# Graph network, layer 0: bond rows spread by matmuls over 128 rows, two supers' bonds in one transfer, near indices in one byte

## The chip, the cores and the metric

One Trainium2 chip, one core. The time is device microseconds of one execution. The kernel before took 1929.51 us (median of three runs, 1928.19 to 1930.03).

## The reference

Two layers of message passing over a graph with 3125 nodes (32 features) and 100,000 edges sorted by target node (16 bond features each):

```
edge_mats   = (bond @ kernel + bias).reshape(E, 32, 32)
transformed = einsum('eij,ej->ei', edge_mats, x[dst])
x = layernorm(x + segment_sum(transformed, src))              # layer 0

m = relu(concat([x[src], bond]) @ W1.T + b1)
z = segment_mean(m, dst)
x = layernorm(x + relu(z @ W2.T + b2))                        # layer 1
```

The change concerns only the messages of layer 0, `transformed`.

## The kernel before, in words

The program runs five parts one after the other: a prologue (to about 86 us), the message stage (to about 509 us), the sum by source, the hidden stage of layer 1, the sum by target. Each is a block with one stream per engine; a block begins when all engines have ended the one before.

**The messages.** The prologue computes for each node `n` and bond feature `b` the row `kernel[b] @ x[n]` (17 rows of 32 per node, the 17th for the bias) and stores them in `edge_table` in DRAM. As the edges are sorted by target, 125 edges in a row (a *piece*) touch few nodes: 256 rows of that table (15 nodes) hold all that a piece needs, split over two *chunks* of 128 rows. A message is then a sum over those rows, with the edge's bond feature as the weight where the row belongs to the edge's node, else zero. A *super* is 1000 edges, 8 pieces; there are 100. For each super `s` and each of the two chunks `c`:

- *spread* (TensorE, L876 to L882): a matmul with a 0/1 matrix copies each bond feature to the rows of its number, into PSUM. Features are kept as a high and a low part that add up exactly: 32 rows, and a row of ones for the bias, 33. The super's two groups of 500 edges lie at rows 0 to 32 and 64 to 96 of `bonds`, one matmul each.
- *product* (VectorE, L825): 1000 columns, the spread value where `near` (the edge's node, counted from the piece's first) equals the row's node, else 0.
- *turn* (TensorE, L884 to L891): table rows times product, eight matmuls of 125 columns, four side by side in groups of 32 columns of the array, summed over both chunks. The trace counts 16 for them.
- After both chunks: ScalarE copies the result (L842), TensorE transposes it (*send*, L893 to L899), ScalarE copies the messages (L847).

TensorE's order in super `s` (L901): spread of chunk 0, turn of super `s-1` chunk 0, spread of chunk 1, send of `s-2`, turn of `s-1` chunk 1.

**What feeds it.** SP loads, for two supers at a time, the bonds (L805, two transfers, one for each row group) and `near` (L806, one row of DRAM sent to 128 partitions), and half of the table rows (L790); ScalarE issues the other half between its copies, three supers ahead. `bonds` and `near` have two pairs of slots, `table_rows` four slots.

**The chunk of bond rows.** The high and low parts of the first eight supers are made in the prologue. Those of the others are made on the way, four supers at a time, 23 times (GpSimd, L932 to L946): GpSimd loads a chunk (L934), ScalarE makes the high part when it comes to the second super of four (L856), GpSimd subtracts (L939), stores both parts to `bond_parts_dram` (L943), waits for their landing and loads the next. SP waits for a chunk's landing before it loads the bonds of its supers (L799).

Lines that the change touches: the tables in DRAM (L115), `near_16` and its eight subtractions on VectorE (L173, L373), the constant loads (L247), the store of the indices (L282), `near` and `bonds` (L746, L748), `edges` (L795), `spread` (L876), TensorE's waits (L902, L915) and GpSimd's clearing (L925).

Of the kernel before, what the change touches and what calls it, by code (L numbers as in the profile page):

```python
# [25 lines left out]
I16 = mybir.dt.int16  # L26
I32 = mybir.dt.int32
# [33 lines left out]
def first_use(s):  # L61

    return isinstance(s, int) and s == 0
# [16 lines left out]
def gnn_program(nc, x, src_rows, dst_rows, src_cols, dst_cols, bond_rows, edge_kernel, edge_bias, w1_node, w1_edge,  # L80
# [21 lines left out]
    ROWS_DST, ROWS_DST_NEAR, ROWS_SRC = range(3)  # L102
# [12 lines left out]
    row_table = nc.dram_tensor("row_table", (3, E), I16, kind="Internal").ap()  # L115
# [50 lines left out]
    with ExitStack() as ctx:  # L166
# [6 lines left out]
        near_16 = sb(ctx, "near_16", [PREP, PER * GROUP], I16)  # L173
# [73 lines left out]
        consts += [(spread_close_f[at:at + BOND, :, :], spread_close[0:BOND]) for at in range(0, 128, BOND) if at % 64 < SPLIT * BOND]  # L247
        consts += [(spread_close_f[at:at + 1, :, :], spread_close[BOND:ROW]) for at in (SPLIT * BOND, 64 + SPLIT * BOND)]
        consts += [(spread_bond_f[at:at + BOND, :, :], spread_bond) for at in BONDS_AT[:SPLIT]]

        with nc.Block() as block:
            @block.sync
            def _(sp):
# [28 lines left out]
                sp.dma_start(by_prep(row_table[ROWS_DST_NEAR, :]), near_16[:, :]).then_inc(rows_stored, 16)  # L282
# [56 lines left out]
            def _(dve):  # L339
# [31 lines left out]
                for p in range(PREP_PIECES):  # L371
                    at = slice(p * PIECE, (p + 1) * PIECE)
                    step(v.tensor_scalar(near_16[:, at], rows_f[:, 0, at], piece_low[:, p:p + 1], None, ALU.subtract))  # L373
# [310 lines left out]
    def message_stage():  # L684
# [54 lines left out]
        HALF_ROWS = 64  # L739
        BOND_ROWS = SPLIT * BOND + 1  # L740
# [5 lines left out]
        near = sb(ctx, name("near"), [128, TABLE_SLOTS, SUPER], I16)  # L746
        PAIR_SLOTS = TABLE_SLOTS // 2
        bonds = sb(ctx, name("bonds"), [128, PAIR_SLOTS, 2, GROUP], F32R)  # L748
# [44 lines left out]
        def sync_close(sp):  # L793
            def edges(s, pair):

                start = s * SUPER if isinstance(s, int) else sp.snap(s * SUPER)
                if not early(s, EARLY_SUPERS) and pair == 0:
                    sp.wait_ge(chunk_stored, s * (32 // CHUNK_SUPERS) - 32 * (EARLY_SUPERS // CHUNK_SUPERS - 1))
                    sp.sem_inc(slot_free, 1)  # L799
                if not early(s, TABLE_SLOTS):  # L800
                    sp.wait_ge(product_done, s * CLOSE_CHUNKS - (TABLE_SLOTS - 2) * CLOSE_CHUNKS)
                    sp.sem_inc(slot_free, 1)
                parts = bond_parts_dram[:, bass.ds(start, 2 * SUPER)].rearrange("b (s k e) -> b k s e", s=2, k=SUPER_GROUPS)
                for k in range(SUPER_GROUPS):
                    sp.dma_start(bonds[k * HALF_ROWS:k * HALF_ROWS + SPLIT * BOND, pair, :, :].bitcast(F32), parts[:, k, :, :]).then_inc(bond_loaded[pair], 16)  # L805
                sp.dma_start(near[:, pair * 2:pair * 2 + 2, :], row_table[ROWS_DST_NEAR:ROWS_DST_NEAR + 1, bass.ds(start, 2 * SUPER)].partition_broadcast(128)  # L806
                             ).then_inc(index_loaded[pair], 16)

            def body(s, slot):
                if slot % 2 == 0:  # L810
                    edges(s, slot // 2)
                if not early(s, TABLE_SLOTS):
                    sp.wait_ge(turned_done, s * CLOSE_CHUNKS - (TABLE_SLOTS - 1) * CLOSE_CHUNKS)
                    sp.sem_inc(slot_free, 1)
                load_rows(sp, mybir.EngineType.SP, s, slot, SYNC_PIECES)

            fourfold_loop(sp, body, first=EARLY_SUPERS // TABLE_SLOTS)
# [57 lines left out]
        def tensor_close(pe):  # L875
            def spread(s, slot, c):  # L876

                for k in range(SUPER_GROUPS):
                    rows = slice(k * HALF_ROWS, k * HALF_ROWS + BOND_ROWS)
                    last = nc.tensor.matmul(spread_ps[:, SUPER_GROUPS * c + k, 0:GROUP], spread_close_sb[rows, c, :], bonds[rows, slot // 2, slot % 2, :],  # L880
                                            start=True, stop=True)
                last.then_inc(spread_done, 1)  # L882
# [18 lines left out]
            def body(s, slot):  # L901
                pe.wait_ge(bond_loaded[slot // 2], rounds(s, slot) * 16 * SUPER_GROUPS)  # L902
                for c in range(CLOSE_CHUNKS):
                    if not early(s, 1):
                        pe.wait_ge(product_done, s * CLOSE_CHUNKS - CLOSE_CHUNKS + c + 1)
                    spread(s, slot, c)
                    if c == 1 and not early(s, 2):
                        send(s - 2, slot)
                    if not early(s, 1):
                        before = (slot - 1) % TABLE_SLOTS  # L910
                        if c == 0:
                            pe.wait_ge(table_loaded[before], rounds(s - 1, before) * 16 * PIECES)
                        turn(s - 1, before, c)

            pe.wait_ge(ones_set, SUPER_GROUPS)  # L915
# [9 lines left out]
        def pool_close(pool):  # L925
            for k in range(SUPER_GROUPS):
                at = k * HALF_ROWS + SPLIT * BOND
                nc.gpsimd.memset(bonds[at:at + 1, :, :, :].bitcast(F32), 1.0).then_inc(ones_set, 1)
# [877 lines left out]
```

## Time and profile before

| | |
|---|---|
| median of three runs | 1929.51 us |
| profiled execution, its own time | 1931.87 us |
| its span, first to last instruction | 1930.3 us |
| prologue, message stage | 0 to 86, 86 to 509 us |
| sum by source, hidden stage, sum by target | 512 to 1105, 1105 to 1800, 1800 to 1930 us |
| busy over the span: PE, DVE, ACT, POOL | 1736.0, 1407.5, 1111.9, 611.2 us |

Times are microseconds from the span's start, "mean ns" is of one instruction. PE is TensorE's matmuls, PEld its weight loads, DVE VectorE, ACT ScalarE, POOL GpSimd, SPq and ACTq the DMA issues of SP and ScalarE. A busy PE is not a PE at its peak: the ends of matmuls are modelled. PEclk is the granted clock as a share of 2.4 GHz.

### The profile page before, as it was taken

The page shows a single profiled execution, that of the slowest core. Times are in us where ns is not written, and L with a number is a line of the kernel's source. Part 1 is how long each engine was busy: PE and PEld are TensorE (multiplying, and loading weights), DVE is VectorE, ACT ScalarE, POOL GpSimd, SP SyncE. Part 2 cuts the span into 40 slices and gives each one's busy share as a digit, 9 for nine tenths or more (in the row PEclk, how much of TensorE's full clock was granted, in tenths as well). Part 3 has the DMA queues.
Part 4 walks back from the last instruction along what each step waited for, and adds up shares of the span by engine and source line. Part 5 has one row for each costly group of instructions (what it writes and reads, how often), then busy time and mean ns, then how long its engine had stood idle before and what let it go on. Part 6 is the DMA issues. An engine that isn't in the chain of part 4 may idle for free. (4 is left out here: it accounts for less than half of the span.)

```text
span 1930.3 us, 39962 instructions
## 1 busy us (share of the span) xinstructions
PE 1736.0 (90%) x11550; PEld 1347.2 (70%) x11551; DVE 1407.5 (73%) x1644; ACT 1111.9 (58%) x1632; POOL 611.2 (32%) x513
## 2 busy tenths in 40 slices
PE   4099999999799999999999959999999999999674
PEld 3055555555599999999999946666666666666564
DVE  3156666666699999999999656777777767766784
ACT  4022222221399999999999725665666666665561
POOL 1011111111000000000000058888888888887000
PEclk9999999999999999999999969999999999999655
DMA  8588888888100000000000034444444434443000
GB/s 213 143 207 202 200 203 205 204 204 202 40 1 0 0 0 0 0 0 0 0 0 0 1 80 91 98 100 90 96 95 92 99 92 98 92 93 73 1 0 9
DMA packets 201681, 160.48 MB, mean 83 GB/s; under 512 B 156483, under 2 KB 179637, under 8 KB 201518
## 3 DMA queue, kind: packets, MB, share of 16 engines
q1 hardware_dynamic: 113838, 112.19, 22.6%
q0 software_dynamic: 26928, 27.77, 7.8%
q10 hardware_dynamic: 60880, 20.10, 4.7%
q8 instruction: 16, 0.26, 0.1%
q14 instruction: 19, 0.16, 0.0%
HBM read 137.27 MB, written 22.19 MB: 83 GB/s over the span
## 5 line engine op out<-in xcount | busy, mean ns | idle before, releaser
L1136 PE MATMUL src_sums_ps<-src_place,src_masked 125*128 125x400 f32 x3200 | 582.6, 344 | 5.7 <-DVE src_place L1097 5.7
L1136 PEld LDWEIGHTS src_sums_ps<-src_place,src_masked 125*128 125x128 f32 x3200 | 582.2, 188 | 6.5 <-DVE src_masked L1090 6.4
L1380 POOL DMA_INDIRECT node_rows_m<-hidden_table,src_id_m x400 | 524.8, 1312 | 122.1 <-issue 117.2
L1401 DVE TENSOR_SCALAR pick_m<-index_m,node_id 128x1000 fp32r<-128x1000 int16 x550 | 422.9, 820 | 188.7 <-PE gather_ps_m L1532 176.8
L1532 PE MATMUL gather_ps_m<-pick_m,pair_parts 128*128 128x500 f32 x1300 | 395.5, 420 | 9.6 <-DVE pick_m L1401 9.6
L825 DVE SCALAR_TENSOR_TENSOR product_m<-near_m,close_node,spread_ps_m 128x1000 f32<-128x1000 int16 x200 | 250.9, 1255 | 180.4 <-PE spread_ps_m L880 178.6
L1058 ACT ACTIVATE src_place<-node_iota,src_quarter_col 125x800 fp32r<-125x800 int16 x300 | 287.7, 959 | 52.9 <-PE src_sums_ps L1136 52.2
L1097 DVE TENSOR_SCALAR src_place<-node_iota,src_quarter_col 125x800 fp32r<-125x800 int16 x500 | 298.7, 631 | 10.6 <-PE src_sums_ps L1136 3.3
L1532 PEld LDWEIGHTS gather_ps_m<-pick_m,pair_parts 128*128 128x128 f32 x1300 | 226.9, 193 | 100.1 <-issue 41.9
L1064 ACT ACTIVATE src_place<-src_place 125x800 fp32r<-125x800 f32 x300 | 247.5, 857 | 0.0
L1090 DVE TENSOR_TENSOR src_masked<-src_parts,src_quarter_mask 125x2048 fp32r<-125x2048 f32 x100 | 228.4, 2284 | 0.1
L880 PE MATMUL spread_ps_m<-bonds_m,spread_close_sb 33*128 33x500 f32 x400 | 156.7, 781 | 54.6 <-DMA bonds_m<-bond_parts_dram 53.2
L1205 POOL MEMSET src_w_blocks<- 128x192 f32 x1 | 0.3, 263 | 632.7 <-POOLq L1047 632.7
L1423 ACT ACTIVATE hidden_m<-hidden_ps_m,b_sb 48x500 f32<-48x500 f32 x200 | 134.2, 671 | 84.9 <-PE hidden_ps_m L1494 45.6
L847 ACT ACTIVATE messages<-spread_ps_m 125x256 f32 (+1 forms) x100 | 38.4, 384 | 229.8 <-PE spread_ps_m L898 210.0
L880 PEld LDWEIGHTS spread_ps_m<-bonds_m,spread_close_sb 33*128 33x128 f32 x400 | 57.2, 284 | 129.3 <-issue 93.2
L1503 PE MATMUL hidden_ps_m<-identity_sb,node_rows_m 125*48 125x125 f32 x800 | 108.2, 279 | 39.2 <-DMA node_rows_m<-hidden_table,src_id_m 39.1
L1503 PEld LDWEIGHTS hidden_ps_m<-identity_sb,node_rows_m 125*48 125x48 f32 x800 | 82.2, 125 | 77.5 <-DMA node_rows_m<-hidden_table,src_id_m 54.6
L1413 ACT ACTIVATE pick_m<-index_m,node_id 128x1000 fp32r<-128x1000 int16 x100 | 112.3, 1123 | 11.6 <-DMA index_m<-row_table 8.3
L1427 ACT ACTIVATE turned_m<-turned_ps_m 128x250 f32<-128x250 f32 x100 | 38.1, 381 | 129.2 <-PE turned_ps_m L1470 129.2
L889 PE MATMUL turned_ps_m<-product_m,table_rows_m 128*32 128x125 f32 x1600 | 106.2, 415 | 0.6 <-DMA table_rows_m<-edge_table 0.6
L889 PE MATMUL send_ps_m<-product_m,table_rows_m 128*32 128x125 f32 x1600 | 106.0, 415 | 0.0
(145 smaller groups left out, 1501.4 us busy)
## 6 DMA issues: line engine op xcount, KB each, us to landing
near_m<-row_table SPq DMA_DIRECT2D x50, 500.0 KB, 5.0
table_rows_m<-edge_table ACTq DMA_DIRECT2D x400, 32.0 KB, 3.4
table_rows_m<-edge_table SPq DMA_DIRECT2D x400, 32.0 KB, 3.5
bonds_m<-bond_parts_dram SPq DMA_DIRECT2D x100, 125.0 KB, 3.3
index_m<-row_table SPq DMA_DIRECT2D x50, 250.0 KB
bond_m<-bond_parts_dram SPq DMA_DIRECT2D x100, 125.0 KB
bond_m<-bond_parts_dram SPq DMA_DIRECT2D x200, 62.5 KB
mask_m<-half_table SPq DMA_DIRECT2D x100, 125.0 KB
```

Of the source, the lines that this page charges most:

```text
L825: nc.vector.scalar_tensor_tensor(out=by_group(product[:, slot % 2, c, :]), in0=by_group(near[:, slot, :]), scalar=close_node[:, c:c + 1], ...
L880: last = nc.tensor.matmul(spread_ps[:, SUPER_GROUPS * c + k, 0:GROUP], spread_close_sb[rows, c, :], bonds[rows, slot // 2, slot % 2, :], s ...
L889: last = nc.tensor.matmul(to[w * D:(w + 1) * D, j * PIECE:(j + 1) * PIECE], table_rows[:, slot, q, c, :], product[:, slot % 2, c, q * PIEC ...
L1058: nc.scalar.activation(place[:, t, :], node_iota[:, 0:QUARTER_NODES], ACT.Abs, bias=src_quarter_col[:, bass.ds(s * BATCH + t, 1)], scale=- ...
L1064: nc.scalar.activation(made, made, ACT.Relu, bias=1.0, scale=-1.0).then_inc(act_placed, 1)
L1090: nc.vector.tensor_tensor(masked[:, slot % SLOTS, :, :, :], parts[:, slot % 2, :, :].unsqueeze(2).to_broadcast(shape), quarter_mask[:, bas ...
L1097: nc.vector.tensor_scalar(place[:, t, :], node_iota[:, 0:QUARTER_NODES], src_quarter_col[:, bass.ds(s * BATCH + t, 1)], None, ALU.is_equal ...
L1136: last = nc.tensor.matmul(sums_ps[:, a, b, 0:HALF_QUARTER], masked[:, slot, t, 2 * a:2 * a + 2, :].rearrange("p q c -> p (q c)"), place[:, ...
L1380: pool.indirect_dma_start(node_rows[:, slot, t, :], None, hidden_table, bass.IndirectOffsetOnAxis(src_id[:, at:at + 1], 0)).then_inc(rows_ ...
L1401: nc.vector.tensor_scalar(pick[:, pick_slot(h), :], index[:, slot, :], node_id[:, h:h + 1], None, ALU.is_equal).then_inc(pick_ready, 1)
L1503: last = nc.tensor.matmul(hidden_ps[0:HID, k, t * EDGE_TILE:(t + 1) * EDGE_TILE], node_rows[:, slot, k * GROUP_TILES + t, :], identity_sb[ ...
L1532: last = nc.tensor.matmul(gather_ps[:, slot * SUPER_GROUPS + k, 0:GROUP], pair_parts[:, h, :, :, :].rearrange("p a s d -> p (a s d)"), pic ...
```

## The change

Four edits that belong together. The bonds of a super now lie in one group of 33 rows with 1000 columns, the other 95 rows of the buffer are zero, and the 0/1 matrix has zeros there; both matmuls of a pair read all 128 rows and use the same weights. The bonds of two supers then come in one transfer with runs of 8000 bytes, where there were two with runs of 2000. `near` has one byte for an index, in the prologue's table, in the transfer and in VectorE's operand. GpSimd clears the whole buffer before it sets the row of ones, and SP waits for that before the first load. Three of the six loads of the 0/1 matrix fall away.

```diff
-    row_table = nc.dram_tensor("row_table", (3, E), I16, kind="Internal").ap()
+    row_table = nc.dram_tensor("row_table", (2, E), I16, kind="Internal").ap()
+    near_table = nc.dram_tensor("near_table", (1, E), U8, kind="Internal").ap()
...
-        consts += [(spread_close_f[at:at + BOND, :, :], spread_close[0:BOND]) for at in range(0, 128, BOND) if at % 64 < SPLIT * BOND]
-        consts += [(spread_close_f[at:at + 1, :, :], spread_close[BOND:ROW]) for at in (SPLIT * BOND, 64 + SPLIT * BOND)]
+        consts += [(spread_close_f[at:at + BOND, :, :], spread_close[0:BOND]) for at in range(0, SPLIT * BOND, BOND)]
+        consts += [(spread_close_f[SPLIT * BOND:SPLIT * BOND + 1, :, :], spread_close[BOND:ROW])]
...
-                    step(v.tensor_scalar(near_16[:, at], rows_f[:, 0, at], piece_low[:, p:p + 1], None, ALU.subtract))
+                    step(v.tensor_scalar(near_8[:, at], rows_f[:, 0, at], piece_low[:, p:p + 1], None, ALU.subtract))
...
-        near = sb(ctx, name("near"), [128, TABLE_SLOTS, SUPER], I16)
+        near = sb(ctx, name("near"), [128, TABLE_SLOTS, SUPER], U8)
-        bonds = sb(ctx, name("bonds"), [128, PAIR_SLOTS, 2, GROUP], F32R)
+        bonds = sb(ctx, name("bonds"), [128, PAIR_SLOTS, 2, SUPER], F32R)
...
+                if first_use(s):
+                    sp.wait_ge(ones_set, 2)
...
-                for k in range(SUPER_GROUPS):
-                    sp.dma_start(bonds[k * HALF_ROWS:k * HALF_ROWS + SPLIT * BOND, pair, :, :].bitcast(F32), parts[:, k, :, :]).then_inc(bond_loaded[pair], 16)
-                sp.dma_start(near[:, pair * 2:pair * 2 + 2, :], row_table[ROWS_DST_NEAR:ROWS_DST_NEAR + 1, bass.ds(start, 2 * SUPER)].partition_broadcast(128)
+                sp.dma_start(bonds[0:SPLIT * BOND, pair, :, :].rearrange("b s e -> b (s e)").bitcast(F32), bond_parts_dram[:, bass.ds(start, 2 * SUPER)]).then_inc(bond_loaded[pair], 16)
+                sp.dma_start(near[:, pair * 2:pair * 2 + 2, :], near_table[0:1, bass.ds(start, 2 * SUPER)].partition_broadcast(128)
...
-                    rows = slice(k * HALF_ROWS, k * HALF_ROWS + BOND_ROWS)
-                    last = nc.tensor.matmul(spread_ps[:, SUPER_GROUPS * c + k, 0:GROUP], spread_close_sb[rows, c, :], bonds[rows, slot // 2, slot % 2, :],
-                                            start=True, stop=True)
+                    last = nc.tensor.matmul(spread_ps[:, SUPER_GROUPS * c + k, 0:GROUP], spread_close_sb[:, c, :],
+                                            bonds[:, slot // 2, slot % 2, k * GROUP:(k + 1) * GROUP], start=True, stop=True)
...
-            for k in range(SUPER_GROUPS):
-                at = k * HALF_ROWS + SPLIT * BOND
-                nc.gpsimd.memset(bonds[at:at + 1, :, :, :].bitcast(F32), 1.0).then_inc(ones_set, 1)
+            nc.gpsimd.memset(bonds[:, :, :, :].bitcast(F32), 0.0).then_inc(ones_set, 1)
+            pool.wait_ge(ones_set, 1)
+            nc.gpsimd.memset(bonds[SPLIT * BOND:SPLIT * BOND + 1, :, :, :].bitcast(F32), 1.0).then_inc(ones_set, 1)
```

GpSimd at the start of the message stage, before (names without their buffer numbers; the chunk's load is the first link of the chain above):

```order
L963 COMPARE_AND_BRANCH
L928 MEMSET bonds_m 1x2000 x2
L934 DMA chunk_whole_m<-bond_rows 128x1x500
L939 TENSOR_TENSOR chunk_low_m<-chunk_whole_m,chunk_high_m 128x500 [waits high_done_m0]
L943 DMA bond_parts_dram<-chunk_high_m 8x16x500 [waits low_done_m0]
```

and in the change:

```order
L962 COMPARE_AND_BRANCH
L925 MEMSET bonds_m 128x4000
L927 MEMSET bonds_m 1x4000 [waits ones_set_m0]
L933 DMA chunk_whole_m<-bond_rows 128x1x500
L938 TENSOR_TENSOR chunk_low_m<-chunk_whole_m,chunk_high_m 128x500 [waits high_done_m0]
L942 DMA bond_parts_dram<-chunk_high_m 8x16x500 [waits low_done_m0]
```

The chunk's first load now stands behind two memsets of 4000 columns, the second of which waits for the first.

SP at the same place, before (TENSOR_LOAD reads the pieces' first rows, ISA are register instructions):

```order
L963 COMPARE_AND_BRANCH
L805 DMA bonds_m<-bond_parts_dram 32x2x500 x2
L806 DMA near_m<-row_table 128x2000
L786 TENSOR_LOAD piece_first
L790 ISA
```

and in the change:

```order
L962 COMPARE_AND_BRANCH
L805 DMA bonds_m<-bond_parts_dram 32x2000 [waits ones_set_m0]
L806 DMA near_m<-near_table 128x2000
L786 TENSOR_LOAD piece_first
L790 ISA
```

One bond load stands where two did, and the first one waits for GpSimd's memsets, with the near load and SP's table rows behind it.

## Rows read from the trace of the kernel before

**Rows 1.** Stretches: length; busy us (count) of PE, PEld, DVE, ACT, POOL; PEclk, DMA share, GB/s.

```profile
100.00:500.00 400.00, 400.00 (x3686) 217.68 (x3678) 243.50 (x194) 85.97 (x216) 69.97 (x91) 1.00 0.82 199
```

**Rows 2.** Timeline, PE, one super: start, us, engine, line, out<-in, count.

```profile
293.25 0.79 PE L880 MATMUL spread_ps_m<-bonds_m,spread_close_sb 33*128 33x500 f32 x2
293.96 1.06 PE L889 MATMUL turned_ps_m<-product_m,table_rows_m 128*32 128x125 f32 x16
294.95 0.79 PE L880 MATMUL spread_ps_m<-bonds_m,spread_close_sb 33*128 33x500 f32 x2
...
297.38 0.79 PE L880 MATMUL spread_ps_m<-bonds_m,spread_close_sb 33*128 33x500 f32 x2
```

**Rows 3.** Transposes by source line: ns min/median/max, first to last start.

```profile
L898 PEld LDWEIGHTS spread_ps_m<-identity_sb,turned_m x200: 284/308/333, 101.4 to 507.9; 128*125 128x125 f32 x100
L898 PE MATMUL spread_ps_m<-identity_sb,turned_m x200: 417/496/576, 101.4 to 508.1; 128*125 128x128 f32 x100
...
L1479 PE MATMUL send_ps_m<-identity_sb,turned_m x200: 270/271/374, 1158.2 to 1794.7; 128*125 128x128 f32 x100
```

**Rows 4.** Table of stretches, L1136 alone (sum by source): PE, PEld, PEclk, DMA share, GB/s.

```profile
519.10:525.20 6.10, 6.01 (x18) 5.98 (x19) 1.00 0.00 0
525.30:531.00 5.70, 5.70 (x33) 5.70 (x33) 1.00 0.00 0
```

**Rows 5.** Timeline, GpSimd and ScalarE, one chunk of bond rows.

```profile
294.33 0.60 POOL L934 DMA_DIRECT2D chunk_whole_m<-bond_rows  x1 [6.81 <-issue]
...
300.17 0.62 ACT L856 ACTIVATE chunk_high_m<-chunk_whole_m 128x500 fp32r<-128x500 f32 x1 [2.28 <-issue]
...
310.99 0.60 POOL L934 DMA_DIRECT2D chunk_whole_m<-bond_rows  x1 [6.97 <-issue]
```

**Rows 6.** By source line: chunk loads' landing (L934), stores' landing (L943), splits (L856).

```profile
DMA to landing us min/median/max: 4.3/4.5/5.8
...
DMA to landing us min/median/max: 4.3/5.4/7.0
...
L856 ACT ACTIVATE chunk_high_m<-chunk_whole_m x23: 619/620/622, 100.4 to 465.5; 128x500 fp32r<-128x500 f32 x23
```

**Rows 7.** Timeline, PE, hidden stage behind 1485 us.

```profile
1485.09 1.20 PE L1532 MATMUL gather_ps_m<-pick_m,pair_parts 128*128 128x500 f32 x2
1486.22 1.06 PE L1470 MATMUL turned_ps_m<-hidden_m,w_sb 128*32 128x250 f32 x8
1487.21 1.43 PE L1532 MATMUL gather_ps_m<-pick_m,pair_parts 128*128 128x500 f32 x4
```

**Rows 8.** The same at 1303 us.

```profile
1303.55 0.72 PE L1532 MATMUL gather_ps_m<-pick_m,pair_parts 128*128 128x500 f32 x2
1304.20 0.63 PE L1470 MATMUL turned_ps_m<-hidden_m,w_sb 128*32 128x250 f32 x8
```

**Rows 9.** Table of stretches around 1484 us, columns as in rows 1.

```profile
1481.10:1484.40 3.30, 1.26 (x9) 0.81 (x9) 0.83 (x2) 1.41 (x3) 2.67 (x3) 1.00 0.45 98
1484.50:1487.80 3.30, 3.30 (x16) 1.45 (x15) 1.06 (x1) 0.45 (x2) 2.69 (x3) 0.50 0.16 19
1487.90:1491.20 3.30, 3.30 (x20) 2.53 (x19) 2.04 (x3) 1.98 (x3) 2.69 (x3) 1.00 0.22 42
```

**Rows 10.** VectorE's products by source line: ns min/median/max, first to last start.

```profile
L825 DVE SCALAR_TENSOR_TENSOR product_m<-near_m,close_node,spread_ps_m x200: 1247/1256/1256, 92.4 to 502.4; 128x1000 f32<-128x1000 int16 x100
```

**Rows 11.** Timeline, ScalarE, end of the message stage.

```profile
483.99 1.91 ACTq L790 DMA_DIRECT2D table_rows_m<-edge_table  x4
...
508.55 0.38 ACT L847 ACTIVATE messages<-spread_ps_m 125x256 f32<-125x256 f32 x1 [0.88 <-PE spread_ps_m L898]
```

**Rows 12.** Start of the stage: memsets by line, then timelines of SP and PE.

```profile
L928 POOL MEMSET bonds_m<- 1x2000 f32 x2 | 3.5, 1758 | 63.7 <-issue 63.6
...
65.16 2.42 SPq L276 DMA_DIRECT2D spread_close_f<-spread_close  x6
...
91.14 1.20 PE L880 MATMUL spread_ps_m<-bonds_m,spread_close_sb 33*128 33x500 f32 x4 [52.10 <-DMA bonds_m<-bond_parts_dram]
```

More of the change, by code:

```diff
@@ L26 @@
 I16 = mybir.dt.int16
+U8 = mybir.dt.uint8
 I32 = mybir.dt.int32
@@ L101, in gnn_program @@
     ACC_BANKS = -(-(NODES - WINDOW_NODES) // SPAN)
-    ROWS_DST, ROWS_DST_NEAR, ROWS_SRC = range(3)
+    ROWS_DST, ROWS_SRC = range(2)
     top = ExitStack()
@@ L172, in gnn_program @@
         pick_16 = sb(ctx, "pick_16", [PREP, 2, PER * GROUP], I16)
-        near_16 = sb(ctx, "near_16", [PREP, PER * GROUP], I16)
+        near_8 = sb(ctx, "near_8", [PREP, PER * GROUP], U8)
         halves = sb(ctx, "halves", [PREP, 2, HALVES, PER * GROUP], BF16)
@@ L281, in _ @@
                 sp.dma_start(by_prep(row_table[ROWS_DST, :]), pick_16[:, 0, :]).then_inc(rows_stored, 16)
-                sp.dma_start(by_prep(row_table[ROWS_DST_NEAR, :]), near_16[:, :]).then_inc(rows_stored, 16)
+                sp.dma_start(by_prep(near_table[0, :]), near_8[:, :]).then_inc(rows_stored, 16)
                 sp.dma_start(by_prep(row_table[ROWS_SRC, :]), pick_16[:, 1, :]).then_inc(rows_stored, 16)
@@ L802, in edges @@
                     sp.sem_inc(slot_free, 1)
-                parts = bond_parts_dram[:, bass.ds(start, 2 * SUPER)].rearrange("b (s k e) -> b k s e", s=2, k=SUPER_GROUPS)
-                for k in range(SUPER_GROUPS):
-                    sp.dma_start(bonds[k * HALF_ROWS:k * HALF_ROWS + SPLIT * BOND, pair, :, :].bitcast(F32), parts[:, k, :, :]).then_inc(bond_loaded[pair], 16)
-                sp.dma_start(near[:, pair * 2:pair * 2 + 2, :], row_table[ROWS_DST_NEAR:ROWS_DST_NEAR + 1, bass.ds(start, 2 * SUPER)].partition_broadcast(128)
+                sp.dma_start(bonds[0:SPLIT * BOND, pair, :, :].rearrange("b s e -> b (s e)").bitcast(F32), bond_parts_dram[:, bass.ds(start, 2 * SUPER)]).then_inc(bond_loaded[pair], 16)
+                sp.dma_start(near[:, pair * 2:pair * 2 + 2, :], near_table[0:1, bass.ds(start, 2 * SUPER)].partition_broadcast(128)
                              ).then_inc(index_loaded[pair], 16)
@@ L901, in body @@
             def body(s, slot):
-                pe.wait_ge(bond_loaded[slot // 2], rounds(s, slot) * 16 * SUPER_GROUPS)
+                pe.wait_ge(bond_loaded[slot // 2], rounds(s, slot) * 16)
                 for c in range(CLOSE_CHUNKS):
@@ L913, in body @@
                         turn(s - 1, before, c)
-            pe.wait_ge(ones_set, SUPER_GROUPS)
+            pe.wait_ge(ones_set, 2)
             fourfold_loop(pe, body)
```

2 lines of the change are left out of this document (removed).

## The prediction

> **What bounds the kernel now.** I read the message stage first, because every edit lies in it or ahead of it. The table of stretches shows TensorE busy for all 400 us between 100 and 500 us, VectorE for 244, ScalarE for 86, and the DMA engines at 0.82 [rows 1]. So TensorE's order of work sets the pace. The timeline gives one super in pieces [rows 2]: a pair of spread matmuls holds the array for 0.71 us until the turn behind it starts, a turn 0.99, the second pair with the transposes and the second turn the rest, 4.13 us in all. The pieces follow without a gap.
>
> The next thing to see is the clock. The same transpose of 128 columns takes 417 to 576 ns here and 270 ns in the hidden stage [rows 3]. That is the ratio of the two levels, 1.2 and 2.4 GHz. The clock column reads 1.00 for this stage, but it reads 1.00 also for 519.1 to 525.2 us, where 18 matmuls take 6.0 us, as for the stretch behind it, where 33 of the same kind take 5.7 [rows 4]. So the column is no witness ahead of 525 us, and **the message stage runs at 1.2 GHz from end to end**. TensorE binds because it is slow.
>
> Third, what is close behind TensorE. GpSimd prepares bond rows four supers at a time: load a chunk, wait for ScalarE's split, subtract, store, wait for the landing, load the next. In the cycle shown a load is issued at 294.33, ScalarE splits at 300.17, the next load goes out at 310.99 [rows 5]: 16.66 us. The load lands 4.5 us (median) after its issue [rows 6], here near 298.8. Only about 1.3 us of the cycle is therefore waiting for ScalarE to come round; the other 15.3 us are a chain in which each step waits for the one before, and none of them is TensorE's. All 22 cycles together, split to split from 100.4 to 465.5 us, give a mean of 16.6 [rows 6].
>
> **What the change costs and gives, part by part.**
>
> *Spread matmuls over 128 rows.* Before, the two matmuls of a pair sit on rows 0 to 32 and 64 to 96 and run side by side. After, both use all rows and run one behind the other. The hidden stage has this very shape, two matmuls 128x128 by 500 columns of the same type between other work. At 1.2 GHz such a pair takes 1.13 us until the column-tiled turn behind it starts, and that turn 0.99 [rows 7]. At 2.4 GHz the pair takes 0.65 [rows 8]. So the edit alone is a loss of 1.13 - 0.71 = 0.42 us per pair at the low level and a small gain at the high one. The Trainium skill, "TensorE: Matmul & The Clock Gate", section on why this matters for your kernels, says that matmuls of few rows gain by sitting in distinct row groups, where they run concurrently, and that a small one takes as long as a full one. By that rule the change gives away one matmul in two: 200 pairs by 0.42, 84 us lost. The trace agrees on the price.
>
> What decides is whether the clock rises. In the hidden stage it fell to 0.50 at 1484.4 and was back at 1.00 after 1487.8 [rows 9]. What TensorE did in between, from 1485.09 on, was a full-row pair, a column-tiled turn and the start of the next full-row pair [rows 7]. That is the sequence that the new message loop runs: pair, turn, pair, transposes, turn. In the old loop the same sequence with 33-row pairs in those places went on for over 400 us and the clock never rose. The only difference in kind is the one that this change removes. I take it that the clock rises within the first few supers.
>
> *The super at 2.4 GHz.* TensorE: two pairs 2 x 0.65, two turns at half of 0.99 each, transposes about 0.3: 2.6 us. VectorE: two products of 1.256 [rows 10]: 2.5. ScalarE: two copies of 0.38 and 1.91 of DMA issues [rows 11], 2.7, and an estimate of 0.2 between them: 2.9. So the loop's own pace would be near 3.1, a saving of 1.0 us per super. It can be had only where the chunk chain allows it.
>
> *Where that saving goes.* 22 cycles can shrink only from 16.6 to 15.3 us, as ScalarE then waits for the chunk itself: 22 x 1.3 = **28.6 us gained**. Behind the last split at 465.5 no chunk is awaited. The ten supers to the last copy at 508.55 [rows 6, 11] go from 4.13 to 3.1: **10 us gained**.
>
> *Near indices of one byte, bond rows in one transfer.* 500 KB per pair of supers become 250 KB, and two issues become one. The DMA share of 0.82 is not full, and TensorE, which would wait for late bonds, rows or products, is busy all the time [rows 1]. So I cost these at nothing: the cover is that rows and indices are issued some three supers ahead. The bound on the side of a gain is the rival of the shorter chain, 29 us. A VectorE input of one byte has no row here; the nearest is the 1.256 us with two bytes [rows 10], and VectorE's 2.5 of 3.1 us leaves 0.6 us per super before a slower product would matter. I take the same 1.256, and on the side of a loss that cover is the bound: 0.
>
> *Clearing the buffer.* GpSimd now clears 128x4000 and then sets a row of 4000, where it set two rows of 2000 at 1.76 us each [rows 12]. An estimate from that row: twice the columns in twice the time, 3.5 us each, 7 in all. SP's first bond load now waits for both, and queued behind it on SP are the first near load and SP's half of the table rows; TensorE's first spread at 91.14 waits for those bonds [rows 12]. Ahead of the stage SP issues three fewer constant loads of the six that take 2.42 [rows 12], 1.2 us earlier if SP's queue ends the prologue, which I take. 7 - 1.2, and about 0.8 back because the first two pairs issue one load less: **5 us lost**, bounds 0 (if table rows were late anyway) and 7.
>
> *Low clock left over.* Until the first rise, and each time that a wait of ScalarE drains TensorE, some supers run at 1.2 GHz, at 4.7 to 5.0 us (2 x 1.13 + 2 x 0.99 + 0.43 to 0.73) against 3.8 in the chain. I take two or three such supers that aren't made up: **2 us lost**, bounds 0 and 20.
>
> **Sum**: -28.6 - 10 + 5 + 2 = -31.6. The profiled execution took 1931.87 us (span 1930.3), so it would take 1900.3; it stands 2.4 above the median of 1929.51, so the median becomes **1898**. This case's own range: chain 15.0 to 15.6 us (6.6 us either way), start 0 to 7, low clock 0 to 10: 1878 to 1915.
>
> **Rivals.** *The clock stays at 1.2 GHz.* Then each pair costs 0.42 more: +84 over 200 pairs, or down to +55 if the transposes' weights, 0.28 to 0.33 us [rows 3], load behind a full-row matmul in 98 supers, and +5 for the start: 1990 to 2018, say 2003. This is the side on which the change is slower. It decides at one point: if the full-row pairs in the message stage show 1.13 us and not 0.65. For it: TensorE was never at rest in that stage and still stayed low. Against: the stretch at 1484 us rose from the same sequence. Chance 0.14.
>
> *The clock swings.* With the chain in charge TensorE idles 2 or 3 us per cycle, and the clock may fall each time; the hidden stage lost it after a wait of that size (1.26 us busy of 3.3 before 1484.4) [rows 9]. If a third to a half of the cycles run low, at 4 x 4.8 = 19.2 us, the mean cycle is 16.6 to 17.2: 0 to +14, with half the tail's gain and the start: 1928 to 1944; with a fifth, 1915. Chance 0.10 for 1915 to 1944.
>
> *The chain gets shorter too.* Half the near bytes and one bond transfer in place of two leave the queues emptier. If loads and stores land at their lowest, 4.3 us each against medians of 4.5 and 5.4 [rows 6], a cycle loses 1.3 more: 22 x 1.3 = 29, so 1869. Against: a shorter cycle brings all other transfers closer together, and the share stays near 0.8. The Trainium skill, "DMA: Bandwidth & Descriptors", section on latency and other measured facts, says that the memory's access time goes from 0.2 to 2 us with load and that a lighter load makes the fixed cost of a DMA smaller; by that rule this rival gains, and no run here shows how much. Chance 0.08 for below 1878.
>
> **How the numbers follow.** Forecast 0.66, low clock 0.14, swings 0.10, shorter chain 0.08, and 0.02 for slower in a way that I don't see. A measurement here can tell about 0.2%, 3.9 us, from no change. Faster by more than that is the forecast, the shorter chain and half of the swings: 0.79. Within it: 0.04. Slower: 0.17. The range of 1860 to 1936 holds all of the forecast, most of the shorter chain and of the swings, some 0.8; the low clock at 2003 lies outside.
>
> **What would show it.** The spread matmuls' mean near 0.4 us and transposes of 270 ns in the message stage, pairs 0.65 us apart from their turns. Clock records at 1.00 before 500 us. TensorE no longer busy throughout. ScalarE's split waiting for the chunk's DMA in nearly every cycle, and chunk loads 15.3 us apart. VectorE's products unchanged at 1.25. Bonds first landing some 5 us later in the stage. I am wrong if the pairs show 1.13, if chunk loads come every 19 us or more, or if something other than the chunk (near, bonds or table rows) is what TensorE waits for.

## The result, and the profile after

The changed kernel takes 1922.32 us (median of six runs, 1917.88 to 1923.32), the kernel before 1930.01 in the same comparison: ratio 0.9958, 95% interval 0.9947 to 0.9969. That is 7.7 us faster, a quarter of the 31.6 that were forecast. The profiled execution took 1923.32 us with a span of 1921.7. Nearly all of the difference lies in the message stage and ahead of it: the last copy of messages ended at 508.93 us before [rows 11] and ends at 501.67 now, 7.3 us earlier. Lines from 877 on carry a number lower by one than before.

First the stretches of the changed kernel, with the columns of rows 1:

```profile
100.00:500.00 400.00, 316.20 (x3787) 193.87 (x3780) 245.16 (x198) 78.41 (x221) 69.84 (x91) 0.84 0.78 169
300.00:302.90 2.90, 2.90 (x47) 1.85 (x40) 2.71 (x3) 0.00 (x0) 0.31 (x1) 1.00 0.62 142
302.90:305.50 2.60, 0.59 (x2) 0.16 (x2) 1.89 (x2) 0.04 (x1) 0.00 (x0) 1.00 0.91 228
306.00:309.50 3.50, 2.83 (x20) 1.59 (x20) 0.00 (x0) 1.27 (x5) 2.46 (x3) 0.50 0.66 170
```

TensorE is busy 316 of 400 us where it was busy throughout [rows 1]. Within one chunk's cycle it works at 1.00 until 302.9, has next to nothing to do until 305.5, while the DMA engines are at 0.91, and then starts again at 0.50. TensorE's timeline over the same gap:

```profile
298.89 0.72 PE L879 MATMUL spread_ps_m<-bonds_m,spread_close_sb 128*128 128x500 f32 x2
299.54 0.64 PE L888 MATMUL send_ps_m<-product_m,table_rows_m 128*32 128x125 f32 x16
...
302.76 0.73 PE L879 MATMUL spread_ps_m<-bonds_m,spread_close_sb 128*128 128x500 f32 x2
306.67 0.79 PE L897 MATMUL spread_ps_m<-identity_sb,turned_m 128*125 128x128 f32 x2 [3.18 <-ACT turned_m L842]
...
308.39 1.20 PE L879 MATMUL spread_ps_m<-bonds_m,spread_close_sb 128*128 128x500 f32 x2
309.52 0.86 PE L888 MATMUL send_ps_m<-product_m,table_rows_m 128*32 128x125 f32 x12
```

A pair takes 0.65 us until its turn before the gap and 1.13 behind it, the two numbers of rows 7 and 8. The first rise is in the first supers of the stage, where a pair of 1.13 us is followed by one of 0.55:

```profile
102.58 1.20 PE L879 MATMUL spread_ps_m<-bonds_m,spread_close_sb 128*128 128x500 f32 x2
103.71 0.80 PE L888 MATMUL send_ps_m<-product_m,table_rows_m 128*32 128x125 f32 x16
104.44 0.71 PE L879 MATMUL spread_ps_m<-bonds_m,spread_close_sb 128*128 128x500 f32 x2
104.99 0.38 PE L897 MATMUL spread_ps_m<-identity_sb,turned_m 128*125 128x128 f32 x2
```

So the clock rose, as forecast, and it falls again behind the gaps. What TensorE waits for is ScalarE's copy (L842), and ScalarE stands in front of the split of the next chunk. The views by source line show for what; they are those of the chunk's load, its stores and the split:

```profile
L933 POOL DMA_DIRECT2D chunk_whole_m<-bond_rows x23: 602/602/792, 90.5 to 465.9; - x23
...
DMA to landing us min/median/max: 5.4/6.0/7.0
```

```profile
DMA to landing us min/median/max: 4.1/5.4/8.5
```

```profile
L856 ACT ACTIVATE chunk_high_m<-chunk_whole_m x23: 619/619/621, 105.1 to 472.1; 128x500 fp32r<-128x500 f32 x23
its engine sat idle before it (us, times) until:
  DMA chunk_whole_m<-bond_rows: 130.9, 22
```

The split waits for the chunk's load in all 22 cycles, as the prediction said. But the load lands 6.0 us after its issue and not 4.5 [rows 6], and the mean cycle is (472.1 - 105.1) / 22 = 16.68 us, where 15.3 was forecast and 16.6 was measured before. The next view, timelines of GpSimd, SP and ScalarE in one cycle, shows what else is under way:

```profile
299.71 0.60 POOL L933 DMA_DIRECT2D chunk_whole_m<-bond_rows  x1 [6.46 <-issue]
299.94 0.34 SPq L805 DMA_DIRECT2D bonds_m<-bond_parts_dram  x1
299.95 2.01 ACTq L790 DMA_DIRECT2D table_rows_m<-edge_table  x4
300.37 0.38 SPq L806 DMA_DIRECT2D near_m<-near_table  x1
305.46 0.62 ACT L856 ACTIVATE chunk_high_m<-chunk_whole_m 128x500 fp32r<-128x500 f32 x1 [5.53 <-DMA chunk_whole_m<-bond_rows]
308.71 0.60 POOL L942 DMA_DIRECT2D bond_parts_dram<-chunk_low_m  x1
316.00 0.60 POOL L933 DMA_DIRECT2D chunk_whole_m<-bond_rows  x1 [6.70 <-issue]
```

Chunk, bonds, near indices and ScalarE's table rows go out within 0.7 us. In the kernel before, SP's part of the timeline behind the load at 294.33 [rows 5] was:

```profile
297.38 0.86 SPq L805 DMA_DIRECT2D bonds_m<-bond_parts_dram  x2
298.43 0.36 SPq L806 DMA_DIRECT2D near_m<-row_table  x1
```

There the bonds left 3 us behind the load, which was about to land. The cycle shown is no exception: over the stage's timelines, the bond transfer nearest to a chunk's load left between 1.3 us ahead of it and 1.1 us behind it in the changed kernel, and 1.7 to 3.4 us behind it before, from the third load on. Last, the two ends of the stage in the changed kernel: GpSimd's memsets by line, SP's and TensorE's first rows, and ScalarE's last.

```profile
L925 POOL MEMSET bonds_m<- 128x4000 f32 x1 | 3.4, 3431 | 61.3 <-issue 61.3
L927 POOL MEMSET bonds_m<- 1x4000 f32 x1 | 3.4, 3422 | 0.1
```

```profile
90.54 0.33 SPq L805 DMA_DIRECT2D bonds_m<-bond_parts_dram  x1
...
94.27 2.00 PE L879 MATMUL spread_ps_m<-bonds_m,spread_close_sb 128*128 128x500 f32 x4 [55.66 <-DMA bonds_m<-bond_parts_dram]
...
484.81 0.38 ACT L847 ACTIVATE messages<-spread_ps_m 125x256 f32<-125x256 f32 x1 [1.99 <-PE spread_ps_m L897]
487.42 0.38 ACT L847 ACTIVATE messages<-spread_ps_m 125x256 f32<-125x256 f32 x1 [1.95 <-PE spread_ps_m L897]
...
501.29 0.38 ACT L847 ACTIVATE messages<-spread_ps_m 125x256 f32<-125x256 f32 x1 [0.57 <-PE spread_ps_m L897]
```

The account of the stage, before against after: first split 100.37 to 105.07, **4.7 us lost**; 22 cycles 365.1 to 367.0, **1.9 lost**; last split to last copy 43.4 to 29.6, **13.8 gained**. Together 7.2, the 508.93 against 501.67.

### The profile page after: what moved, and what is told of

The parts are those of the page before. It is cut to its first block and busy times, and to the rows that moved or that the text cites. A ratio compares the mean times of both kernels' runs of the same rounds, so it can differ in the third digit from the quotient of the medians.

```text
span 1921.7 us, 39825 instructions
## 1 busy us (share of the span) xinstructions
PE 1639.6 (85%) x11550; PEld 1317.2 (69%) x11551; DVE 1411.6 (73%) x1644; ACT 1102.1 (57%) x1632; POOL 614.9 (32%) x513
## 5 line engine op out<-in xcount | busy, mean ns | idle before, releaser
L1400 DVE TENSOR_SCALAR pick_m<-index_m,node_id 128x1000 fp32r<-128x1000 int16 x550 | 430.0, 833 | 180.5 <-PE gather_ps_m L1531 168.0
L825 DVE SCALAR_TENSOR_TENSOR product_m<-near_m,close_node,spread_ps_m 128x1000 f32<-128x1000 uint8 x200 | 247.9, 1255 | 180.2 <-PE spread_ps_m L879 153.9
L879 PE MATMUL spread_ps_m<-bonds_m,spread_close_sb 128*128 128x500 f32 x400 | 164.0, 496 | 61.5 <-DMA bonds_m<-bond_parts_dram 58.9
L879 PEld LDWEIGHTS spread_ps_m<-bonds_m,spread_close_sb 128*128 128x128 f32 x400 | 68.9, 216 | 109.1 <-issue 107.8
L847 ACT ACTIVATE messages<-spread_ps_m 125x256 f32 (+1 forms) x100 | 37.9, 379 | 183.7 <-PE spread_ps_m L897 103.7
L897 PE MATMUL spread_ps_m<-identity_sb,turned_m 128*125 128x128 f32 x200 | 49.0, 332 | 80.5 <-ACT turned_m L842 80.4
L897 PEld LDWEIGHTS spread_ps_m<-identity_sb,turned_m 128*125 128x125 f32 x200 | 42.0, 226 | 99.7 <-ACT turned_m L842 92.9
```

Source lines behind the costliest of these rows:

```text
L825: nc.vector.scalar_tensor_tensor(out=by_group(product[:, slot % 2, c, :]), in0=by_group(near[:, slot, :]), scalar=close_node[:, c:c + 1], ...
L1400: nc.vector.tensor_scalar(pick[:, pick_slot(h), :], index[:, slot, :], node_id[:, h:h + 1], None, ALU.is_equal).then_inc(pick_ready, 1)
```

## The experiments

All are edits of one of the two kernels. "Landing" is the median from issue to landing of the chunk's load, "cycle" the distance from the first split to the last, divided by 22; both come from the views shown above.

| run | kernel | us | landing | cycle |
|---|---|---|---|---|
| - | before | 1930.0 | 4.5 | 16.60 |
| - | changed | 1922.3 | 6.0 | 16.68 |
| 1 | changed, chunk load early | 1881.3 | 4.2 | 14.63 |
| 2 | before, chunk load early | 1929.7 | 4.2 | 16.55 |
| 3 | changed, 33 rows | 2013.2 | 4.2 | 19.85 |
| 4 | changed, bonds in two transfers | 1915.9 | 5.3 | 16.32 |
| 5 | changed, bonds behind the chunk's load | 1903.1 | 5.2 | 15.53 |
| 6 | changed, no near indices | 1908.0 | 5.5 | 16.05 |
| 7 | changed, no bonds | 1901.6 | 5.0 | 15.65 |
| 8 | changed, cleared by pair | 1917.8 | 5.9 | 16.60 |
| 9 | changed, near of two bytes | 1931.0 | 6.2 | 16.96 |
| 10 | before, near of one byte | 1928.9 | 4.4 | 16.64 |
| 11 | changed, early and cleared by pair | 1880.9 | 4.3 | 14.93 |
| 12 | as 11, stores ahead of the load | 1895.1 | 7.6 | 15.50 |
| 13 | changed, no near indices, no bonds | 1882.5 | 4.6 | 14.87 |
| 14 | as 1, no near indices | 1869.3 | 4.3 | 14.21 |
| 15 | as 1, bonds in two transfers | 1903.0 | 4.8 | 15.40 |

**Does the chain hold the loop? Runs 1 and 2.** The next chunk's load needs only the subtract to be done, not the stores' landing.

```diff
                 pool.sem_inc(chunk_ready, 1)
+                if again:
+                    load(i + 1)
                 for part, of in ((bond_parts_dram[0:BOND, :], chunk_high), ...
...
-            with pool.Fori(1, BOND_CHUNKS) as i:
-                load(i)
-                split(i)
+            with pool.Fori(1, BOND_CHUNKS - 1) as i:
+                split(i, True)
+            split(BOND_CHUNKS - 1, False)
```

> The changed kernel; GpSimd issues the next chunk's load right behind its subtract, ahead of the two stores, and no longer after their landing. Theory (the chunk chain holds the loop, and a third of it is the load): what is left of the chain is split to stores 3.3 us and their landing some 6, about 9.5 us, less than four supers at 2.65 to 3.1 us, so a cycle falls from 16.7 to 10.6 to 12.4 us and the kernel by 22 times 4.3 to 6.1, 95 to 134 us: about 1790 to 1830. Rival (the DMA engines' rate is close behind: share 0.79 at 16.7 us, so full at 13.2): a cycle of 13.2 to 14.6, 1845 to 1877, with the DMA share above 0.9 from 100 us on. Rival (the chain doesn't hold the loop): 1922 within 5 us.

> The kernel before the change with the same edit. Theory (TensorE at 1.2 GHz sets 4.13 us per super there, 16.5 per four, and the chain only follows): 1930, at most 5 us faster, ScalarE's split no longer waits for the chunk. Rival (the chain held that kernel too): faster by 20 us or more.

The same edit is worth 41 us in the changed kernel (ratio to the kernel before 0.9743, 0.9727 to 0.9759, against 0.9958) and nothing in the kernel before (0.9997, 0.9987 to 1.0007). So the chain holds the changed kernel, and TensorE held the one before. The cycle fell by 2.05 us only; 14.63 is the upper end of the rival with the DMA engines, 1881 is 4 us above it, and the DMA share between 110 and 420 us is 0.88. Run 1 has a new wait. The stretches around one show the DMA side (columns as above; the share counts each packet's whole time where it starts, so it can pass 1), and the waits of 110 to 420 us show the count (us, times, longest):

```profile
319.00:322.00 3.00, 2.01 (x32) 1.01 (x24) 2.26 (x2) 0.65 (x2) 0.00 (x0) 1.00 0.90 214
322.00:325.50 3.50, 0.00 (x0) 0.00 (x0) 0.00 (x0) 0.65 (x2) 0.00 (x0) 0.81 1.15 221
```

```profile
PE spread_ps_m L879 <- DMA bonds_m<-bond_parts_dram: 49.1, 21, 4.9
```

About once per cycle TensorE now waits for bonds; in the cycle shown they went out at 318.09, behind the chunk's load (315.83) and its stores (316.45 and 317.05).

**What lets the clock rise? Run 3.** The spread matmuls read only the rows that hold data.

```diff
-                    last = nc.tensor.matmul(spread_ps[:, SUPER_GROUPS * c + k, 0:GROUP], spread_close_sb[:, c, :],
-                                            bonds[:, slot // 2, slot % 2, k * GROUP:(k + 1) * GROUP], start=True, stop=True)
+                    last = nc.tensor.matmul(spread_ps[:, SUPER_GROUPS * c + k, 0:GROUP], spread_close_sb[0:SPLIT * BOND + 1, c, :],
+                                            bonds[0:SPLIT * BOND + 1, slot // 2, slot % 2, k * GROUP:(k + 1) * GROUP], start=True, stop=True)
```

> The changed kernel, but its spread matmuls read only the 33 rows that hold data (rows 0 to 32, one pair behind the other, not side by side); same numbers computed. Theory (the clock rises because the array's full rows are used): it stays at 1.2 GHz in the message stage, a pair takes about 1.13 us until its turn, 0.42 more than side by side, and the kernel 1980 to 2020 us. Rival (it rises because two matmuls of a pair now follow one another): warm pairs of 0.65 us, records of 1.00 before 500 us, 1922 within 5.

2013.2 us, 83 slower than the kernel before. TensorE's timeline:

```profile
301.27 1.20 PE L879 MATMUL spread_ps_m<-bonds_m,spread_close_sb 33*128 33x500 f32 x2
302.40 1.06 PE L888 MATMUL send_ps_m<-product_m,table_rows_m 128*32 128x125 f32 x16
303.39 1.20 PE L879 MATMUL spread_ps_m<-bonds_m,spread_close_sb 33*128 33x500 f32 x2
```

A pair takes 1.13 us in the middle of the stage, and the stage's TensorE is busy for all of 100 to 500 us. The columns streamed, the order and the number of matmuls are those of the changed kernel; only the rows differ. So in this stage it is the full rows, and not the order one behind the other, that let the clock rise. This run is also the changed kernel's data edits at the low level: bonds in one transfer, bytes halved, and the chunk's load lands in 4.2 us. The one big transfer by itself does not hold it up; in this run, from the second load on, the bonds nearest to a load left 2.8 to 4.5 us ahead of it, so it does not show the two side by side.

**Why does the load land late? Runs 4 to 7, 9 and 13.** T1 is coincidence with bonds and near indices, T2 the long runs of the one bond transfer, T3 the near indices alone (in the text of run 5, T3 is the traffic of the whole cycle). In run 4 TensorE also waits for two bond transfers where it waited for one.

```diff
-                sp.dma_start(bonds[0:SPLIT * BOND, pair, :, :].rearrange("b s e -> b (s e)").bitcast(F32), bond_parts_dram[:, bass.ds(start, 2 * SUPER)]).then_inc(bond_loaded[pair], 16)
+                parts = bond_parts_dram[:, bass.ds(start, 2 * SUPER)].rearrange("b (s k e) -> b k s e", s=2, k=SUPER_GROUPS)
+                for k in range(SUPER_GROUPS):
+                    sp.dma_start(bonds[0:SPLIT * BOND, pair, :, k * GROUP:(k + 1) * GROUP].bitcast(F32), parts[:, k, :, :]).then_inc(bond_loaded[pair], 16)
```

> The changed kernel, but the bond rows of two supers again in two transfers with runs of 2000 bytes, as before the change. Theory T1 (the chunk's load lands late because SP's bonds and near indices wait for the same store landing and go out with it): median landing of chunk loads stays at 6.0 within 0.3 us, time 1922 within 6. Rival T2 (the 8000-byte runs of the one transfer hold the chunk's packets up): landing back at about 4.5, cycles 1.5 shorter, 1889 within 8.

1915.9, landing 5.3: between the two. The landing gets 0.7 us shorter but the cycle only 0.36. The rest comes back at another link of the same chain: the store of the low parts lands in 6.5 us (median of 150 to 450 us) where it took 6.0. Near indices, which are not in the chain, land 5.4 us after issue where they took 3.8. The shape of the transfer has a part, then, and half of it comes back.

```diff
                     sp.wait_ge(chunk_stored, s * (32 // CHUNK_SUPERS) - 32 * (EARLY_SUPERS // CHUNK_SUPERS - 1))
                     sp.sem_inc(slot_free, 1)
+                    if not (isinstance(s, int) and s >= SUPERS - CHUNK_SUPERS):
+                        sp.wait_ge(chunk_loaded, s * (16 // CHUNK_SUPERS))
+                        sp.sem_inc(slot_free, 1)
```

> The changed kernel, but SP issues the bond rows and near indices of every second pair only when the next chunk's load has landed, no longer at the moment in which that load is issued; bytes, runs and transfers are the same. T1 (the load lands late because bonds and near indices, released by the same store landing, go out with it): landing falls from 6.0 to about 4.3 us, as in the kernel of 33 rows (4.2), a cycle from 16.7 to 15.0, 22 times 1.7 = 37 less: 1885 within 8, unless TensorE then waits for the late bonds. T2 or T3 (run length, or the traffic of the whole cycle): landing above 5.3 us, time 1922 within 8 or longer.

1903.1, landing 5.2, cycle 15.53: with the same bytes and the same transfers, sent later, 19 us come back, half of what T1 asked for. For the rest the trace offers the other pair's bonds, which now go out some 2 us ahead of the load (299.38 against 301.84 in one cycle); no run moves those too. TensorE also waits for bonds, 37 times, 63 us in all, but this does not set the cycle: the split still waits for the chunk's load 22 times, 105.5 us.

```diff
-                sp.dma_start(near[:, pair * 2:pair * 2 + 2, :], ...).then_inc(index_loaded[pair], 16)
+                if early(s, TABLE_SLOTS):
+                    sp.dma_start(near[:, pair * 2:pair * 2 + 2, :], ...).then_inc(index_loaded[pair], 16)
+                else:
+                    sp.sem_inc(index_loaded[pair], 16)
```

> The changed kernel without the near-index loads after the first two pairs (the indices of the first four supers are used again and again, so the messages are those of other nodes; all instructions but these 48 DMAs stay). T1: the burst behind the store landing has only the bonds beside the chunk's load, landing 5.0 to 5.4 us, 22 times 0.6 to 1.0, 1900 to 1909. T2 (8000-byte bond runs alone): landing stays at 6.0 within 0.3, 1922 within 6. T3 (near indices alone): landing 4.5 or less, 1885.

> The changed kernel without the bond-row loads after the first two pairs (the bond rows of the first four supers are used again; the waits stay). T1: the burst has only the near indices beside the chunk's load, landing 5.0 to 5.4 us, 1900 to 1909. T2: landing 4.5 or less, 1885 within 6. T3: landing stays at 6.0 within 0.3, 1922 within 6.

Run 6 leaves the near indices out behind the first two pairs, run 7 the bonds by the same edit, run 13 both. The first four supers' indices or rows are then used again, so the messages are those of other edges; the waits stay.

> The changed kernel without the near-index and without the bond-row loads after the first two pairs (the first four supers' indices and rows are used again; waits stay). Theory (these two loads are the whole burst): landing 4.2 to 4.5 us as in kernels where it goes out alone, cycle 14.6 to 15.0, 22 times 1.7 to 2.1 less, 1876 to 1885. Rival (table rows of ScalarE and SP have a part in it): landing 4.8 or more, cycle above 15.2, 1890 or more.

Without near indices the landing is 5.5 and the time 1908.0, without bonds 5.0 and 1901.6, without both 4.6 and 1882.5. Neither alone is the cause (T2 wanted 6.0 and 4.5, T3 the reverse). Both savings add, roughly: 14.3 and 20.8 us make 35, and 39.8 were measured. The rival of run 13, a part of the table rows, asked for a landing of 4.8 or more and a cycle above 15.2; neither came. The view by source line of run 13:

```profile
L862 ACT ACTIVATE chunk_high_m<-chunk_whole_m x23: 619/619/621, 104.9 to 431.9; 128x500 fp32r<-128x500 f32 x23
...
  DMA chunk_whole_m<-bond_rows: 96.7, 22
```

It is still the chain that holds run 13, in all 22 cycles, and the cycle of 14.87 lies below the 15.3 that the prediction reckoned with, as the stores land sooner too (5.0 for 5.4).

Run 9 gives `near`, its table and the prologue's tile two bytes again:

```diff
-        near = sb(ctx, name("near"), [128, TABLE_SLOTS, SUPER], U8)
+        near = sb(ctx, name("near"), [128, TABLE_SLOTS, SUPER], I16)
```

> The changed kernel with near indices of two bytes again (500 KB per pair of supers for 250). Theory (near indices go out in the same burst as the chunk's load; taking their 250 KB away shortened the landing by 0.5 us and the cycle by 0.6): landing about 6.5 us, cycles 17.2 to 17.4, 22 times 0.5 to 0.7 more, 1933 to 1938. Rival (only the bonds count, whose packets lie ahead of near's in SP's queue): 1922 within 4.

1931.0 (ratio 1.0016, 1.0005 to 1.0027), landing 6.2, cycle 16.96: the direction of the theory, with about half its size in landing and cycle. With near indices of two bytes the change would have gained nothing.

One detail of T1 fell. The texts of runs 4 and 5 say that the stores' landing releases the bonds. SP's waits in the changed kernel between 110 and 470 us are these:

```profile
SPq L814 <- PE turned_ps_m L888: 26.6, 18, 2.6
SPq L814 <- PE send_ps_m L888: 19.6, 17, 1.8
SPq L799 <- DMA bond_parts_dram<-chunk_low_m: 0.8, 1, 0.8
```

SP waits for that landing (L799) once, and 35 times for TensorE's turns, which free the slots of its table rows (L814). Read from these waits, and not tested by a run of its own, the bonds meet the load because chain and loop run in step: the split holds ScalarE, ScalarE holds TensorE, TensorE's turns time SP's queue, and the same four supers come round at the same place of each cycle.

**The near indices in the kernel before: run 10.** The edit gives `near` and its table one byte there and nothing else.

```diff
-        near = sb(ctx, name("near"), [128, TABLE_SLOTS, SUPER], I16)
+        near = sb(ctx, name("near"), [128, TABLE_SLOTS, SUPER], U8)
```

> The kernel before the change with near indices of one byte, nothing else. Theory (TensorE at 1.2 GHz covers all transfers there): 1930 within 4, clock records as before, DMA share below 0.84. Rival (near bytes count there too): faster by 8 us or more.

1928.9 (ratio 0.9998, 0.9988 to 1.0008): nothing, with the DMA share of 100 to 500 us at 0.72 for 0.82. Bytes that are worth 8.7 us behind the chain are worth nothing behind a slow TensorE.

**The start: runs 8 and 11.** GpSimd clears and sets one pair's half at a time; SP's first load waits for the first half.

```diff
-            nc.gpsimd.memset(bonds[:, :, :, :].bitcast(F32), 0.0).then_inc(ones_set, 1)
-            pool.wait_ge(ones_set, 1)
-            nc.gpsimd.memset(bonds[SPLIT * BOND:SPLIT * BOND + 1, :, :, :].bitcast(F32), 1.0).then_inc(ones_set, 1)
+            for pair in range(PAIR_SLOTS):
+                if pair > 0:
+                    pool.wait_ge(ones_set, pair * 2)
+                nc.gpsimd.memset(bonds[:, pair, :, :].bitcast(F32), 0.0).then_inc(ones_set, 1)
+                pool.wait_ge(ones_set, pair * 2 + 1)
+                nc.gpsimd.memset(bonds[SPLIT * BOND:SPLIT * BOND + 1, pair, :, :].bitcast(F32), 1.0).then_inc(ones_set, 1)
+            pool.wait_ge(ones_set, PAIR_SLOTS * 2)
```

> The changed kernel, but GpSimd clears and sets the bond buffer pair by pair, and SP's first bond load waits for the first pair's two memsets only (about 3.4 us in place of 6.85). Theory (the clearing is in front of the stage): first spread 3.4 us earlier, message stage ends 3 us earlier, 1919 within 1.5. Rival (the first split waits for table rows that ScalarE and SP issue meanwhile): first spread earlier, first split at 105 as before, 1922 within 1.5.

> The changed kernel with the chunk's load behind the subtract and the buffer cleared pair by pair. Theory (the two savings lie in different stretches and add): 1881.3 - 4.5 = 1877 within 3. Rival (the earlier start meets the same transfers and is given back): 1881 within 2.

Run 8: 1917.8, 4.5 us less, first spread at 90.45 for 94.27. So the clearing was in front of the stage. On top of the early load it is worth nothing (1880.9 against 1881.3): the first split comes 5.3 us sooner, at 100.33, and the cycles get 0.3 us longer.

**What holds the early load at 14.6 us? Runs 12, 14 and 15.** Run 12 puts the two stores ahead of the load; run 14 is run 1 with the edit of run 6, run 15 with that of run 4.

```diff
-                if again:
-                    load(i + 1)
                 for part, of in ((bond_parts_dram[0:BOND, :], chunk_high), ...
                     pool.dma_start(...).then_inc(chunk_stored, 16)
+                if again:
+                    load(i + 1)
```

> As the run with early load and clearing by pair, but the two stores are issued ahead of the next chunk's load, both behind the subtract. Theory A (store landing releases the bonds for which TensorE waits 2 us per cycle there): stores 0.6 to 1.2 us earlier, 22 times that less, 1850 to 1865. Theory B (bonds are late as stores, load, bonds and near indices share the DMA engines, whatever the order): 1877 within 4.

> The kernel with the early chunk load, without the near-index loads after the first two pairs. Theory (the DMA engines' time holds it: share 0.88 of 14.63 is 12.9 us per cycle, of which near takes about 2.1 by the difference of the two runs with the late load, 0.79 of 16.68 to 0.69 of 16.05): 10.8 at the same share is 12.3 us per cycle, 22 times 2.3 less, 1825 to 1840. Rival (TensorE waits for bonds in a chain of its own, stores to bonds): cycle 14 or more, 1865 or more.

> The kernel with the early chunk load, and the bond rows in two transfers with runs of 2000 bytes. Theory (DMA time holds it, bytes are equal): 1881 within 4. Rival (the 8000-byte runs delay what goes out beside them, 6 us in the run with two transfers): 1870 to 1876.

No theory of the three came out. Run 12 is 14 us slower than run 11, not faster or equal: the load behind the stores lands in 7.6 us. Run 14 is 12 us faster where the DMA engines' time asked for 41 or more; its share falls to 0.77 between 120 and 420 us, and TensorE still waits for bonds (44 us, 19 times). Its rival did come out: a cycle of 14 or more (14.21) and 1865 or more (1869.3), with TensorE waiting for bonds. So the rate of the DMA engines averaged over a cycle is not the bound. Bonds that meet the stores are the likelier one; no run takes them apart. Run 15 is 22 us slower at equal bytes: VectorE then waits for near indices (30 us, 16 times), which stand behind two bond transfers. Why the same edit gains 6 us in run 4 and costs 22 here was not settled, nor what holds the 14.6. Of the versions that leave nothing out run 1 stays the best, level with run 11: 49 us faster than the kernel before, 41 faster than the changed one.

## Why the prediction missed

- **The clock: right that it rises.** Pairs of 1.13 us until 103.7, of 0.55 to 0.65 from 104.4 on. Run 3 gives the other case its price: its last copy of messages comes 84.9 us later (593.46 for 508.55), 3.3 of them already at the first spread (94.40 for 91.14), so some 82 for the 200 pairs against the 84 worked out from the pair's 0.42. The Trainium skill, "TensorE: Matmul & The Clock Gate", section on why this matters for your kernels, advises distinct row groups for matmuls of few rows. At the low level run 3 agrees, by those 82 us; in the changed kernel the clock that full rows brought outweighs it.
- **The super at the high level: 3.1 us forecast, 2.61 to 2.68 measured** (copies at 484.81, 487.42 and 490.10). TensorE is busy for 16.50 of 17 us from 483 on, so its own 2.6 sets the pace there; ScalarE's issues and copies overlap more than the estimate of 2.9 allowed.
- **The chain binds: right.** The split waits for the load in 22 of 22 cycles.
- **22 cycles by 1.3 us, 28.6 gained: wrong, and this is the step that failed.** Measured is 1.9 lost. The cycle without ScalarE's 1.3 us was taken for a constant of 15.3, with the landing of 4.5 from rows 6. That landing was measured where TensorE set the pace and the bonds left 3 us behind the load. With the chain in charge, they leave with it; the load lands in 6.0, and what ScalarE no longer adds, the DMA does. Runs 5, 6, 7 and 13 bring the cycle to 15.53, 16.05, 15.65 and 14.87 by sending the companions later or leaving them out.
- **Near indices and one bond transfer at nothing: wrong behind the chain.** Run 9 puts near's halving at a gain of 8.7 us, run 4 the one transfer at a loss of 6.4. In the kernel before, near's halving is worth nothing (run 10); the one transfer was not run there.
- **Tail: 10 gained forecast, 13.8 measured**, with the faster super.
- **Start: 5 lost forecast, 4.7 measured at the first split** (3.1 at the first spread, 94.27 for 91.14). The memsets took 3.43 and 3.42 where 3.5 each was estimated, and the first of them begins at 83.60 where it began at 86.36: 2.8 earlier where 1.2 was taken.
- **Low clock left over: 2 lost forecast, not seen as a cost of its own.** Supers at the low level lie in every cycle, but the split behind them waits for the chunk all the same.
- **VectorE's product with one byte: right**, a median of 1256 ns as with two [rows 10].
- **The range.** Its low end does not follow from its terms: 1898 - 6.6 - 5 - 2 is 1884, not 1878. The measured time lies above its high end of 1915.
- **The rivals.** By the number the result lies with the swinging clock, which had 1915 to 1944 and a mean cycle of 16.6 to 17.2. The clock does swing, as that rival said, but not as a cost: the split waits for its load some 6 us in each cycle (130.9 us, 22 times), so faster supers would have waited longer. And the cycle does not follow the clock: 14.87 in run 13 at 0.88 granted between 120 and 420 us, 15.53 in run 5 at 0.95 between 120 and 460. That the number fell into that rival's range is chance. The rival of the shorter chain had the sign wrong for the loads. The Trainium skill, "DMA: Bandwidth & Descriptors", section on latency and other measured facts, says that a lighter load on memory makes a DMA's fixed cost smaller. By the mean over the stage the trace does not follow it: the changed kernel's DMA share is lower (0.78 for 0.82, 169 for 199 GB/s), and the landing longer. What leaves beside the load at its issue tells more: run 13 takes that away, and the landing falls to 4.6.

## What to carry to other kernels

The length of a chain read from a trace holds for the timing in which its transfers then ran. Here, when a faster engine handed the loop to a chain of DMAs, the other queues fell into step with it; so look at what will go out beside each link. And when an engine is made faster, look for a link that the chain behind it can do without (here the load waited for stores that it did not need): taking it out was worth 0 before the change and 41 us after.

## What the runs showed of the hardware

- With spread matmuls of 33 rows one behind the other TensorE was busy for all of 100 to 500 us and its pairs stayed at 1.13 us (1.2 GHz); the same matmuls over 128 rows, of which 95 hold zeros, came to 0.55 to 0.65 us (2.4 GHz) in the first supers, and in the stretch shown the clock was at 0.50 behind the gap.
- A memset by GpSimd of 128x4000 takes about as long as one of 1x4000: 3431 and 3422 ns.
- The same 250 KB load lands in 4.2 us in runs 1 to 3, in 6.0 in the changed kernel, where two others of 250 KB leave with it, in 4.6 where these are left out (run 13), and in 7.6 behind two stores of that size (run 12).
